# Moving list rounds of the second image pair behind tiles of the last pass, and one subtraction in five to TensorE

### What is the reference?

```python
center = jnp.einsum('nchw,oc->nohw', feature, w_center)
step = jax.nn.relu(jnp.einsum('nchw,oc->nohw', feature, w_step))
prob = jax.nn.sigmoid(jnp.einsum('nchw,oc->nohw', feature, w_prob))
offset = jnp.transpose(center * step, (0, 2, 3, 1)) * STRIDE
th = jnp.minimum(jnp.round(gh[None] + offset[..., 0]), h - 1)
tw = jnp.minimum(jnp.round(gw[None] + offset[..., 1]), w - 1)
tgt = jnp.mod((th * w + tw).reshape(n, h * w).astype(jnp.int32), h * w)
sample = jax.vmap(lambda idx: grid_flat.at[idx].set(grid_flat))(tgt).reshape(n, h, w, 2)
...
sampled = _grid_sample_bilinear(feature, ngrid)
proped = sampled * prob + feature * (1.0 - prob)
return feature * prob + proped * (1.0 - prob)
```

### What was edited?

- `last_drain`: `far_items` and the second near round of the second pair leave it. The near round stands behind tile 0 of the last pass, `far_items` behind tile 7 (`FAR_AT`), the leftover rounds behind tile 11 (`LEFT_AT`).
- The last whole group of the second pair gets step windows of its own (in `planes`), so that they load ahead of the group before being done; three DMAs on SyncE change their order.
- The third output slot lies past `keys`, which stay in use longer; `count_row` gets its own tile.
- GpSimd gathers the two static rounds of the second pair ahead of the far items and the leftover counts.
- In the last part of five, TensorE first multiplies `x` by minus the identity into PSUM and adds the transposes; VectorE blends that part straight from PSUM, the other four parts in one instruction, and then does the last subtraction over the whole tile.

```diff
@@ -47,6 +47,7 @@
 RUN = ROWS * W // P
 PART = 5
 PARTS = RUN // PART
+BARE = (PARTS - 1) * PART
 AHEAD = 2
 HALF = 2
 STEPS = ROWS // HALF
@@ -72,6 +73,8 @@
 SLICES = ((0, 3), (3, 6))
 STATIC = len(SLICES)
 SPARE = PAIRS * STATIC
+FAR_AT = 7
+LEFT_AT = 11
 FIRST_ROUND_AT = GROUP * (SLICES[0][1] + 2) + 5
@@ -195,16 +198,18 @@
         rivals_flat = first_only[:, at:at + rival_n]
         rivals = rivals_flat.rearrange("p (i a) -> p a i", i=P)
         at += rival_n
+        past_keys = at
         tbuf = first_only[:, at:at + tbuf_n].rearrange("p (m n) -> p m n", m=MIXED)
         at += tbuf_n
         cbuf = first_only[:, at:at + cbuf_n].rearrange("p (k n) -> p k n", k=2)
         at += cbuf_n
         planes = first_only[:, at:at + 8 * N_MAIN]
         tile_n = ROWS * W
-        assert tile_n <= keys_n
+        assert tile_n <= tbuf_n + cbuf_n + 8 * N_MAIN
         s3_slots = [fbuf[:, k, :] for k in range(SRING)]
-        o3_slots = [obuf[:, 1, :], obuf[:, 0, :], first_only[:, 0:tile_n]]
+        o3_slots = [obuf[:, 1, :], obuf[:, 0, :], first_only[:, past_keys:past_keys + tile_n]]
         ident = sb("ident", [P, P])
+        minus = sb("minus", [P, P])
         w_off = sb("w_off", [P, 4, QUAD])
         w_gt = sb("w_gt", [P, P])
         mix = sb("mix", [P, MIXED, P])
@@ -243,7 +248,7 @@
         lost = sb("lost", [P, PAIR])
         toi = sb("toi", [P, PAIR], I32)
         moved = sb("moved", [P, ITEMS * C])
-        count_row = moved[0:1, 0:PAIR * P]
+        count_row = sb("count_row", [1, PAIR * P])
         moved_far = sb("moved_far", [P, PAIR * C])
         s_const = sem("s_const")
@@ -347,8 +353,15 @@
         def of_images(ap, n):
             return ap[:, 0:PAIR * n].rearrange("q (b i) -> q b i", b=PAIR)
-        def win_of(n):
-            return win[:, 0:SIDE * PAIR * (n + 2)].rearrange("q (b s i) -> q b s i", b=PAIR, s=SIDE)
+        def win_of(n, ap=win):
+            return ap[:, 0:SIDE * PAIR * (n + 2)].rearrange("q (b s i) -> q b s i", b=PAIR, s=SIDE)
+
+        planes16 = planes.bitcast(F16)
+
+        def own_windows(p, group):
+
+
+            return p == PAIRS - 1 and group == GROUPS - 1
         conv_v = ps_b[:, 2, 0:W]
         rest_v = ps_b[:, 3, 0:P]
@@ -513,8 +526,14 @@
                 sp.wait_ge(s_stored, (at_group(group, p) + (2 if n == N_MAIN else 1)) * 16)
+                if own_windows(p, group):
+                    sp.wait_ge(s_free, PAIRS * (GROUPS + 1))
+                    for b in range(PAIR):
+                        sp.dma_start(win_of(n, planes16)[:, b], windows(p, b, group * (P * N_MAIN), n)
+                                     ).then_inc(s_win_last, 16)
+                    return
                 if not (isinstance(group, int) and group == 0 and p == 0):
-                    sp.wait_ge(s_near, at_group(group, p))
+                    sp.wait_ge(s_near, at_group(group, p) - (1 if p == PAIRS - 1 and group == GROUPS else 0))
                 for b in range(PAIR):
                     sp.dma_start(win_of(n)[:, b], windows(p, b, group * (P * N_MAIN), n)).then_inc(s_win, 16)
                 if n == N_TAIL:
@@ -575,12 +594,12 @@
                 sp.wait_ge(s_done2, 1)
                 load3_rows(0)
                 store_steps(last, GROUPS, N_TAIL)
-                store_best(last, GROUPS - 2, N_MAIN)
                 load_windows(last, GROUPS - 1, N_MAIN)
                 load3_rows(1)
-                store_best(last, GROUPS - 1, N_MAIN)
+                store_best(last, GROUPS - 2, N_MAIN)
                 load_windows(last, GROUPS, N_TAIL)
                 load3_rows(2)
+                store_best(last, GROUPS - 1, N_MAIN)
                 store_best(last, GROUPS, N_TAIL)
             def stage3(p):
@@ -691,6 +710,19 @@
                             mm = pe.transpose(flat[:, r * P:(r + 1) * P], sampled[:, j * PART + r, :], ident[:, :])
                         mm.then_inc(s_st, 1)
+                    def turn_difference(j):
+
+                        pe.wait_ge(s_df, g * PARTS + (j - 1))
+                        flat = flat_a[:, (k * PARTS + j) % 2]
+                        by_pixel = ring[:, k % XRING, :].rearrange("p (q r) -> p r q", r=RUN)
+                        for at, size in ((0, 4), (4, 1)):
+                            pe.matmul(flat[:, at * P:(at + size) * P].rearrange("p (r q) -> p r q", r=size), minus[:, :],
+                                      by_pixel[:, j * PART + at:j * PART + at + size, :], start=True, stop=False)
+                        for r in range(PART):
+                            mm = pe.matmul(flat[:, r * P:(r + 1) * P], sampled[:, j * PART + r, :], ident[:, :],
+                                           start=False, stop=r in (3, PART - 1))
+                        mm.then_inc(s_st, 1)
+
                     def gate(j):
                         if not static or g >= 1 or j >= 2:
                             pe.wait_ge(s_sg, g * STEPS + (j - 1))
@@ -705,8 +737,9 @@
                     pe.wait_ge(s_f[k % XRING], filled(k, i, XRING))
                     for j in range(STEPS):
                         gate(j)
-                    for j in range(2, PARTS):
+                    for j in range(2, PARTS - 1):
                         turn(j)
+                    turn_difference(PARTS - 1)
                 return step
             for g in range(ALL + 1):
@@ -938,10 +971,8 @@
                 for part in nears:
                     part(GROUPS - 2, N_MAIN)
                 set_far_rounds(p)
-                far_items(p)
                 for part in nears:
                     part(GROUPS - 1, N_MAIN)
-                near_round(p, 1, p * STATIC + 1, *SLICES[1])
                 for part in nears:
                     part(GROUPS, N_TAIL)
                 near_counts(p)
@@ -949,10 +980,15 @@
             def finish_list(t):
+                p = PAIRS - 1
                 if t == 0:
-                    set_near_rounds(PAIRS - 1)
-                    near_items(PAIRS - 1)
+                    near_round(p, 1, p * STATIC + 1, *SLICES[1])
                     dve.wait_ge(s_table, (GROUPS + 1) * 16 * PAIRS)
+                if t == FAR_AT:
+                    far_items(p)
+                if t == LEFT_AT:
+                    set_near_rounds(p)
+                    near_items(p)
             kn_all = keys[:, 0, :]
             a0 = keys[:, 1, :]
@@ -1098,9 +1134,14 @@
                 def best_of(group, n):
                     e = planes_of(n)
-                    v = win_of(n)
                     begin(group, 0)
-                    dve.wait_ge(s_win, (group + (GROUPS + 1) * p + 1) * (16 * PAIR))
+                    if own_windows(p, group):
+                        v = win_of(n, planes16)
+                        dve.wait_ge(s_win_last, 16 * PAIR)
+                    else:
+                        v = win_of(n)
+                        own = 1 if p == PAIRS - 1 and group == GROUPS else 0
+                        dve.wait_ge(s_win, (group + (GROUPS + 1) * p + 1 - own) * (16 * PAIR))
                     found = [ts(e[s * SIDE + k], v[:, :, s, k:k + n], float(-((s - 1) * W + k - 1)),
                                 float(SELF + (s - 1) * W + k - 1), ALU.is_equal, ALU.mult)
                              for s in range(SIDE) for k in range(SIDE)]
@@ -1318,7 +1359,7 @@
                     if not static or g >= ORING:
                         dve.wait_ge(s_out[k % ORING], filled(k - ORING, i, ORING))
                     dve.wait_ge(s_f[k % XRING], filled(k, i, XRING))
-                    for j in range(PARTS):
+                    for j in range(PARTS - 1):
                         dve.wait_ge(s_st, g * PARTS + (j + 1))
                         run = slice(j * PART, (j + 1) * PART)
                         nc.vector.tensor_tensor(
@@ -1326,11 +1367,18 @@
                             flat_a[:, (k * PARTS + j) % 2, 0:PART * P].rearrange("p (r q) -> p q r", r=PART),
                             f.rearrange(by_run, r=RUN)[:, :, run],
                             ALU.subtract).then_inc(s_df, 1)
+                    dve.wait_ge(s_gq, (g + 1) * STEPS)
+                    dve.wait_ge(s_st, (g + 1) * PARTS)
+                    o_runs, z_runs = (ap.rearrange(by_run, r=RUN) for ap in (o, zbuf[:, k % 2, :]))
+                    nc.vector.scalar_tensor_tensor(
+                        o_runs[:, :, BARE:RUN], z_runs[:, :, BARE:RUN], 0.25,
+                        flat_a[:, (k * PARTS + PARTS - 1) % 2, 0:PART * P].rearrange("p (r q) -> p q r", r=PART),
+                        ALU.subtract, ALU.mult).then_inc(s_df, 1)
+                    dve.wait_ge(s_df, g * PARTS + (PARTS - 1))
+                    ins = nc.vector.scalar_tensor_tensor(o_runs[:, :, 0:BARE], z_runs[:, :, 0:BARE], 0.25,
+                                                         o_runs[:, :, 0:BARE], ALU.subtract, ALU.mult)
+                    own3.done(ins)
                     dve.wait_ge(s_df, (g + 1) * PARTS)
-                    dve.wait_ge(s_gq, (g + 1) * STEPS)
-
```

(19 more changed lines are left out.)

### Where does the old version spend its time?

How to read it: one execution, slowest core, us unless ns; L and a number is a source line. 1 busy time by engine, 2 the same in 40 slices (tenths; PEclk the granted TensorE clock), 3 DMA queues, 4 the chain that set the end, 5 groups by cost and what they waited for, 6 DMA issues and landing times.

```text
span 2215.5 us, 27369 instructions
## 1 busy us (share of the span) xinstructions
PE 1778.9 (80%) x9000; PEld 1067.4 (48%) x9000; DVE 1678.6 (76%) x2564; ACT 1308.5 (59%) x1674; POOL 355.1 (16%) x307
## 2 busy tenths in 40 slices
PE   6989799878588798842788787888878888888886
PEld 3555455545355455421455455455445444445543
DVE  4443662575775762479999988899989999999998
ACT  5867666667466666522455555655565655665554
POOL 0000000030000525410555355610000000000000
PEclk9999999999799899976899999999999999999998
DMA  7999999999799999983899999999999999999996
GB/s 295 390 381 409 404 391 396 403 373 343 263 348 382 401 387 400 395 315 126 332 425 424 425 426 427 423 428 429 429 426 429 428 428 430 429 430 429 428 428 266
DMA packets 168839, 859.78 MB, mean 388 GB/s; under 512 B 40017, under 2 KB 76658, under 8 KB 117532
## 3 DMA queue, kind: packets, MB, share of 16 engines
q1 hardware_dynamic: 144636, 683.91, 77.2%
q10 hardware_dynamic: 14400, 163.85, 17.4%
q0 software_dynamic: 9696, 10.68, 1.5%
HBM read 513.07 MB, written 348.45 MB: 389 GB/s over the span
## 4 chain that ended last, share of the span: by engine, by line
DMA 32%; PE 29%; DVE 23%; issue 9%; SPq 4%; ACT 1%; DVEq 0%; ACTq 0%; POOLq 0%
DMA fbuf<-sampled_rows 18%; DMA ring<-x 11%; PE ps_a L691 6%; DVE obuf L1332 6%; PE ps_a L662 5%; PE ps_b L698 5%; DVE obuf L1324 4%; PE ps_a L642 4%; PE ps_b L632 4%; DVE first_only L1332 3%; PE ps_b L662 3%; DVE first_only L1324 2%; DMA steps<-obuf 2%; PE ps_b L642 2%; SPq L440 2%
## 5 line engine op out<-in xcount | busy, mean ns | idle before, releaser
L793 ACT ACTIVATE zbuf<-ps_b 128x800 f32<-128x800 f32 x400 | 329.3, 823 | 504.3 <-PE ps_b L698 487.8
L691 PE MATMUL ps_a<-ident,fbuf 128*128 128x128 f32 x2500 | 381.3, 295 | 281.0 <-DMA fbuf<-sampled_rows 132.5
L698 PE MATMUL ps_b<-ring,w_gt 128*128 128x400 f32 x1600 | 595.2, 518 | 4.8 <-ACT zbuf L793 4.7
L691 PEld LDWEIGHTS ps_a<-ident,fbuf 128*128 128x128 f32 x2500 | 289.5, 148 | 406.5 <-DVE obuf L1324 223.8
L698 PEld LDWEIGHTS ps_b<-ring,w_gt 128*128 128x128 f32 x1600 | 298.7, 197 | 249.7 <-ACT zbuf L793 88.7
L796 ACT ACTIVATE zbuf<-zbuf,mhalf 128x800 f32<-128x800 f32 x400 | 385.1, 963 | 13.0
L1324 DVE TENSOR_TENSOR obuf<-ps_a,ring 128x640 f32<-128x640 f32 x335 | 263.6, 820 | 41.6 <-PE ps_a L691 27.0
L771 ACT COPY fbuf<-ps_a 128x1024 f32<-128x1024 f32 x200 | 199.5, 1016 | 115.2 <-PE ps_a L662 115.1
L662 PE MATMUL ps_a<-first_only,mix 128*128 128x512 f32 x532 | 251.6, 605 | 9.9 <-ACT first_only L731 9.2
L1332 DVE SCALAR_TENSOR_TENSOR obuf<-zbuf,obuf 128x3200 f32<-128x3200 f32 x67 | 234.0, 3493 | 6.8
L1335 DVE TENSOR_TENSOR obuf<-ring,obuf 128x3200 f32<-128x3200 f32 x67 | 234.0, 3492 | 2.3
(11 more groups left out here) (193 smaller groups left out, 1673.2 us busy)
## 6 DMA issues: line engine op xcount, KB each, us to landing
ring<-x SPq DMA_DIRECT2D x200, 1600.0 KB, 17.1
fbuf<-sampled_rows SPq DMA_DIRECT2D x100, 1600.0 KB, 24.1
sampled_rows<-fbuf SPq DMA_DIRECT2D x100, 1536.0 KB
out<-obuf ACTq DMA_DIRECT2D x67, 1600.0 KB, 11.7
out<-first_only ACTq DMA_DIRECT2D x33, 1600.0 KB, 11.7
products<-first_only SPq DMA_DIRECT2D x384, 25.0 KB
first_only<-products SPq DMA_DIRECT2D x48, 200.0 KB
sampled_rows<-fbuf SPq DMA_DIRECT2D x100, 64.0 KB
```

The source lines that it names most:

```text
L691: mm = pe.transpose(flat[:, r * P:(r + 1) * P], sampled[:, j * PART + r, :], ident[:, :])
L698: mm = pe.matmul(ps_b[:, (j % 2) * 2 + h, 0:W], w_gt[:, :], f[:, j * HALF + h, :], start=True, stop=True)
L793: nc.scalar.activation(rows, ps_b[:, (j % 2) * 2:(j % 2) * 2 + HALF, 0:W], ACT.Sigmoid).then_inc(s_sg, 1)
```

### How long did it take before?

| what | value |
|---|---|
| time, median of 3 runs | 2213.63 us (2213.3 to 2215.02) |
| profiled execution, its own time | 2217.05 us |
| its span | 2215.5 us |
| DMA moved, mean rate over the span | 859.78 MB, 388 GB/s |
| DMA share and rate, 950 to 1000 us | 0.82, 302 GB/s |
| DMA share and rate, 1000 to 1050 us | 0.36, 116 GB/s |
| DMA share and rate, 1050 to 1100 us | 0.82, 316 GB/s |
| VectorE busy, 1100 to 1150 us | 48.70 us of 50 |
| first of VectorE's parts of three successive tiles in the chain of waits | 1094.99, 1106.14, 1117.30 us |
| VectorE L1324, subtract a part (128x640) | 820 ns each, 5 a tile |
| VectorE L1332 and L1335, blend a tile (128x3200) | 3493 and 3492 ns |
| TensorE L691, five transposes in the chain of waits | 0.78 us |
| TensorE L662, 128x512 | 532 instructions in 251.6 us busy, 0.47 us each |

### What did the forecast say?

The prediction took the 16 DMA engines to bound the kernel from tile 13 of the last pass on, VectorE ahead of that. 28 us saved less 18 returned gave 10 us, likeliest 2203 us, range 2191 to 2214 us.

### Faster or slower?

New time over old: 1.0843, so slower.

The change made the kernel slower: 2401.7 us (median of 6 runs, 2399.42 to 2403.6) against 2214.32 us for the kernel before beside it, a ratio of 1.0843 with a 95% interval of 1.0831 to 1.0855.

What follows compares the result with a forecast made beforehand.

Steps and rivals of the forecast that it cites:

- The step that failed: Last pass, each tile: TensorE's last turn grows about 0.6 us, VectorE's tile falls from 11.15 to about 11.0 us.
- hidden where DMA binds: From tile 13 of the last pass on: VectorE's shorter tile, about 11.0 us, does not show because the DMA engines bound.
- The forecast's own sum: VectorE's tile in the last pass: 11.15 us, less 0.82 us of subtraction, plus about 0.6 us waiting for TensorE.
- the 0.47 us: Time L662 takes for 512 columns, from which the forecast took about 0.6 us for 640 columns in TensorE's last turn.
- 28 us earlier: Start of the last pass: tile 1 ends about 28 us earlier, from 16.5 + 6.0 + 5.3, and DMA saturates that much earlier.
- 20 to 25 us: Behind tile 7: estimated VectorE stall for the far round when its two GpSimd transfers queue; 16.5 us alone.
- 18 us of DMA idle: Given back: 9 to 14 us behind tile 7 (far round) and 5 to 8 us behind tile 11 (leftover round).
- The rival that was named: Far round behind tile 7: transfers of 15 us each, stall past 40 us, kernel 2222 us; chance of slower 0.1.

### Why was the prediction wrong?

It gave 2203 us (2191 to 2214) and a 0.7 chance of faster; 2401.7 us were measured, 8.4% slower than the kernel before.

**The main cause.** TensorE's last transpose turn of every tile, which now also multiplies x by minus the identity, takes 3.66 us in place of 0.78 us, and VectorE waits for it in each of the 100 tiles of the last pass, 302.2 us in all. That makes a tile 13.38 us where DMA needed 11.45: about 189 us over 98 tiles, beside 187 measured. The match is in part luck, as this sum leaves out that the list rounds between tiles cost 31.5 us and the earlier start saved 24. With this subtraction alone, all list rounds where they were, the kernel took 2394.2 us (one run), 181 us more than the kernel before; with the list moves alone it took 2215.1 us; with all of the change but the matmuls by minus the identity, 2210.6 us.

**The step that failed** is the one that said that TensorE's last turn would grow by about 0.6 us, that VectorE's tile would fall from 11.15 to about 11.0 us, and that this would be hidden where DMA binds. Its place in the chain was right: the turn can only start when VectorE has freed a PSUM half, and VectorE waits for its end. Its size was wrong: the turn grew by 2.88 us. The forecast's own sum with that size, 11.15 - 0.82 + 2.88, gives 13.2 us a tile, and 13.38 were measured. The growth has three terms, of which the forecast had half of the first:

- A float32 matmul is two records in this trace, and the 0.47 us were those of one. The first pass has 400 matmuls of 512 columns (4 for each of 100 tiles), and the page of before lists 532 + 268 = 800 records for them, 251.6 + 129.8 = 381.4 us busy: 0.95 us a matmul (the two lines below this list). For 640 columns that scales to 1.19 us, twice the 0.6 of the forecast; with adjacent columns 1.35 us were measured.
- The columns of x lie 100 bytes apart (every 25th pixel), which the first pass's matmul doesn't have. With adjacent columns the same instructions took 1.35 us, with the step 2.53 us: 1.18 us more. The Trainium skill, "SBUF — State Buffer", section "Door 1: The DMA port swizzle", says that SBUF has 16-byte cachelines and that an access pattern needs at least two hits in a line for full bandwidth. By that rule a step of 100 bytes is paid at every element, and the two runs agree: 1.03 us against 0.56 us busy for a record of 512 columns. No other step was run.
- The transposes that are added to PSUM aren't the plain ones any more. The five plain ones of a turn are 5 records and 0.78 us in the chain, the five accumulating ones 10 records and 1.13 us: 0.35 us more.

```profile
L662 PE MATMUL ps_a<-first_only,mix 128*128 128x512 f32 x532 | 251.6, 605 | 9.9 <-ACT first_only L731 9.2
...
L662 PE MATMUL ps_b<-first_only,mix 128*128 128x512 f32 x268 | 129.8, 607 | 4.4 <-ACT first_only L731 4.1
```

The sum is 1.35 + 1.18 + 0.35 = 2.88 us, and 3.66 - 0.78 is 2.88.

**What set the sign.** DMA bounded the last pass before the change by a small margin, 11.45 us a tile against 11.15 us on VectorE, and the forecast held DMA to be the bound after it as well. It took the margin to hide what VectorE saves, which it did, and did not ask how much longer VectorE's tile could get: anything over 0.3 us a tile shows, times 98. Even with adjacent columns a tile took 12.20 us and the kernel 2288.0 us.

**What was right, but small.** The forecast said that the second tile of the last pass would end 28 us earlier. With the list moves alone it ended 27.8 us earlier: VectorE started the third at 1044.45 us against 1072.21. It said that the far round behind tile 7 would hold VectorE for 20 to 25 us; with the moves alone it held it for 20.1 us. It said that 18 us of DMA idle would come back; the windows of that run show 21.4 us, 12.7 around the far round and 8.7 around the leftover round. That leaves 6 us by the trace in place of 10, and the timed ratio of that kernel is 1.0005 (0.9994 to 1.0016). So the moves alone would not have made the kernel faster by a measurable amount either, and where the last few us went is not shown.

**The rival that was named** was the wrong one. It looked for a slower outcome in the far round's two transfers, at 15 us each. With the list moves alone they took 5.57 and 3.35 us, and VectorE waited 3.65 us in all. In the kernel without the matmuls by minus the identity it waited 8.53 us there and the round held it for 25.0 us, and that kernel was no slower than the kernel before.

### What carries over to other kernels?

Before work moves to another engine, work out that engine's part of the loop that hands a buffer back and forth, from instructions of the same kind, count of records and access pattern: two records a float32 matmul, a step of 25 elements, and a transpose written as an accumulating matmul each changed the price here. When a margin of 0.3 us a tile decides which engine sets the pace, a turn that grows by 2.9 us in each of 100 tiles outweighs the 28 us of work that the moves took out of the stretch before the pass. Work put between tiles of a pass that DMA bounds was hidden only in part, for as long as the transfers already queued kept DMA busy: with the list moves alone, stalls of 20.1 and 11.4 us returned 12.7 and 8.7 us of DMA idle.

### What did the runs show of the hardware?

- A float32 matmul whose moving columns are 100 bytes apart kept TensorE busy 1.03 us for a record of 512 columns, against 0.56 us for adjacent columns, at a granted clock of 1.00 over 1300 to 2100 us in both. In the first pass, at a mean granted clock of 0.95 over 0 to 900 us, a matmul of 512 adjacent columns was 0.95 us busy in two records, which at 2.4 GHz would be about 4.5 cycles a column. The Trainium skill, "FP8 and Floating Point Precision", section "TensorE Precision Notes", has true FP32 as four passes through the array; the 4.5 cycles a column of this trace are near that.
- The accumulating transposes, written as matmuls with the identity, ran as two records each (10 for 5) and 1.13 us for five, the plain ones as one record each and 0.78 us for five.
- The DMA share stayed near 1 when DMA was no longer the bound: 0.98 at 369 GB/s after the change, 1.01 at 429 GB/s before it. The time from issue to landing told them apart, 10.6 us against 24.1 us for the same 1600 KB of rows.
